# A two-layer transformer on one core: eviction of two jobs moved to ScalarE and GpSimd, first loads cut in two, scores issued in runs of three pairs

### What does this kernel compute?

```python
# layer 0
mod = silu(c) @ ada_w.T + ada_b            # shifts, scales, gates
h = LN(x) * (1 + scale_msa) + shift_msa
q, k, v = h @ qkv_w.T + qkv_b              # 16 heads of 16
a = where(mask_q & mask_k, q @ k.T * 16 ** -0.5, -1e9)
x = x + gate_msa * ((softmax(a) @ v) @ proj_w.T + proj_b)
h = LN(x) * (1 + scale_mlp) + shift_mlp
x = x + gate_mlp * (gelu(h @ fc1_w.T + fc1_b) @ fc2_w.T + fc2_b)
# layer 1: no mask, no MLP
h = gamma * (LN(x) * ln_g + ln_b) + beta   # gamma, beta from c
h1 = x + (softmax(q @ k.T) / 16 @ v) @ Wp.T + bp
out = gamma * (LN(h1) * ln_g + ln_b) + beta + h1
```

### What does the change do?

Three things. First, `v` and `rows` (value rows; gates in row form) are taken out of PSUM by ScalarE without their bias, and GpSimd adds the bias and does the arithmetic that follows, instead of all on VectorE; this holds for every unit. Second, the beginning: GpSimd fills and masks wait until the second normalisation of x is done; the first load of queries and keys is cut in two, and the first half of the first item's maxima waits for its own half alone; the jobs `qk` 1 and 3 stand ahead of `v`, `mod` and `rows` and no longer at the end. Third, in even steps the second `st` stands ahead of `pv`, and the second `sm` behind the dense work; odd steps stay.

```diff
@@ schedule()
     side += [("kload", 0, 2), ("qload", 0, 2), ("kload", 0, 3), ("qload", 0, 3)]
+    side += [e for j in (1, 3) for _, es in job("qk", 0, j) for e in es]
     side += [e for tp in range(4) for _, es in job("v", 0, tp) for e in es]
     side += [e for _, es in job("mod", 1) for e in es]
     side += [e for n in range(2) for b in range(B) for _, es in job("rows", n, b) for e in es]
-    side += [e for j in (1, 3) for _, es in job("qk", 0, j) for e in es]
...
         plan += [("st", u, i, s, 0), *maxima(ahead, 0)]
+        if now % 2 == 0:
+            plan.append(("st", u, i, s, 1))
         if now >= DEEP - 1:
             before = now - (DEEP - 1)
             plan.append(("pv", before // STEPS, before // KT % ITEMS, before % KT))
...
-        plan += [("st", u, i, s, 1), *maxima(ahead, 1)]
+        if now % 2:
+            plan += [("st", u, i, s, 1), *maxima(ahead, 1)]
...
         plan += dense(now)
+        if now % 2 == 0:
+            plan += maxima(ahead, 1)
@@ taker(e)
-    if kind in ("mod", "rows", "v", "proj", "fc2"):
+    if kind in ("mod", "proj", "fc2"):
         return "dve"
@@ SyncE
+            def load_first():
+                wait_stored(("qk", 0, 5))
+                sp.wait_ge(ones_set[0], 1)
+                for t in range(TILES):
+                    rows_ = slice(t * HALF, t * HALF + ROW_MASK)
+                    sp.dma_start(qd[0][rows_, 0, :], q_rows[0, 0, 0, :, t * PAIRS, :]).then_inc(half_loaded, 16)
+                    sp.dma_start(kd[0][rows_, 0, :], k_rows[0, 0, :, t * PAIRS, :]).then_inc(half_loaded, 16)
+                sp.wait_ge(mask_stored, 16)
+                ... (two mask rows, also half_loaded)
@@ TensorE, sm(e)
-                if m == 0:
-                    pe.wait_ge(k_loaded[g], keys(u))
+                if u + i + m == 0:
+                    pe.wait_ge(half_loaded, 16 * (2 * TILES + 2))
+                if m == (0 if u + i else 2 * TQ):
+                    pe.wait_ge(k_loaded[g], keys(u, g))
                     pe.wait_ge(q_loaded[g], queries(u, i))
@@ ScalarE
+            def rows_(e):
+                act.activation(gate[:, b, n, :], bank_[:, 0:C], ACT.Identity).then_inc(job_act, 1)
+            def v(e):
+                act.activation(va[u % 2][:, 2 * tp:2 * tp + 2, :, 0:HD], bank_.rearrange(...), ACT.Identity).then_inc(job_act, 1)
@@ GpSimd
+            def rows_(e):
+                link(pool.tensor_tensor(g, g, R[("gate_msa", "gate_mlp", "gamma", "beta")[n]], ALU.add))
+                ... (the products that VectorE did)
+            def v(e):
+                pool.tensor_tensor(mine, mine, bias, ALU.add).then_inc(v_done, 1)
...
-                if e == ("xn", 0, 0, 0):
+                if e == ("xn", 0, 0, 1):
+                    pool.wait_ge(xn_done, 8)
                     quarter(0, 0)
+                    ones(0)
                     mask_()
-                    ones(0)
```

More of the change, by code:

```diff
@@ L439, in build @@
         rows_done = sem("rows_done")
+        v_done = sem("v_done")
+        half_loaded = sem("half_loaded")
         job_full = sem("job_full")
@@ L478, in build @@
         block = ctx.enter_context(nc.Block())
+        R = {n: row[:, k, :] for k, n in enumerate(ROWS_KEPT)} | {n: row_first[:, k, :] for k, n in enumerate(ROWS_FIRST)}
         def item(u, i):
@@ L485, in queries, with keys @@
             n = u * QH + i // GROUPS + 1
-            return 16 * (TILES * n + min(n, B * QH))
-        def keys(u):
-            return 16 * (TILES * (u + 1) + min(u + 1, B + 1))
+            return 16 * (TILES * n + min(n, B * QH) - (i % GROUPS == 0))
+        def keys(u, g):
+            return 16 * (TILES * (u + 1) + min(u + 1, B + 1) - (g == 0))
         def banks(e):
@@ L564, in store_parts @@
                         sp.wait_ge(q_loaded[g], queries(u - 2, ITEMS - 1))
-                        sp.wait_ge(k_loaded[g], keys(u - 2))
+                        sp.wait_ge(k_loaded[g], keys(u - 2, g))
                 sp.wait_ge(parts_done[k], (n + 1) // 2)
@@ L585, in read_scores @@
                     sp.wait_ge(mx_full, counts[("sm", u, i, 2 * KT - 1)])
+            def load_first():
[6 more added lines that the diff above has]
+                sp.wait_ge(mask_stored, 16)
+                sp.dma_start(qd[0][ROW_MASK:P:HALF, :, :], mask_rows[0:1, 0:1, 0:QW].to_broadcast([TILES, PAIRS, QW])).then_inc(half_loaded, 16)
+                sp.dma_start(kd[0][ROW_MASK:P:HALF, :, :], mask_rows[0:1, 1:2, :].to_broadcast([TILES, PAIRS, N])).then_inc(half_loaded, 16)
             def load_keys(u, g):
@@ L591, in load_keys @@
                     sp.wait_ge(ones_set[g], 1)
+                if u + g == 0:
+                    for t in range(TILES):
+                        sp.dma_start(kd[0][t * HALF:t * HALF + ROW_MASK, 1, :], k_rows[0, 0, :, t * PAIRS + 1, :]).then_inc(k_loaded[0], 16)
+                    return
                 for t in range(TILES):
@@ L602, in load_queries @@
                 read_scores(*divmod(item(u, i) - GROUPS, ITEMS))
+                if u + i == 0:
+                    for t in range(TILES):
+                        sp.dma_start(qd[0][t * HALF:t * HALF + ROW_MASK, 1, :], q_rows[0, 0, 0, :, t * PAIRS + 1, :]).then_inc(q_loaded[0], 16)
+                    return
                 for t in range(TILES):
@@ L668, in _ @@
                 elif e[0] == "kload":
+                    if e == ("kload", 0, 0):
+                        load_first()
                     load_keys(e[1], e[2])
@@ L765, in pv @@
                 if i == 0:
-                    job_taken(pe, ("v", u, s // 2))
+                    pe.wait_ge(v_done, counts[("v", u, s // 2)])
                 if s == 0:
@@ L866, in qk @@
                 act.activation(qf[:, (n - 1) % 2, :], bank_, ACT.Identity, bias=col[:, c0:c0 + 1]).then_inc(job_act, 1)
+            def rows_(e):
+                _, n, b, _ = e
+                bank_ = job_ready(act, e[:-1])
+                act.activation(gate[:, b, n, :], bank_[:, 0:C], ACT.Identity).then_inc(job_act, 1)
+            def v(e):
+                _, u, tp, _ = e
+                bank_ = job_ready(act, e[:-1])
+                if u > 1:
+                    act.wait_ge(pv_done, counts[("pv", u - 2, ITEMS - 1, KT - 1)])
+                act.activation(va[u % 2][:, 2 * tp:2 * tp + 2, :, 0:HD], bank_.rearrange("p (t h d) -> p t h d", t=2, h=H),
+                               ACT.Identity).then_inc(job_act, 1)
             def mstore(e):
@@ L927, in tanh @@
                 act.activation(g, g, ACT.Tanh, scale=GELU_SCALE).then_inc(tanh_done, 1)
-            does = dict(lnT=lnT, mstore=mstore, st=st, evac=evac, fc1=fc1, tanh=tanh)
+            does = dict(lnT=lnT, rows=rows_, v=v, mstore=mstore, st=st, evac=evac, fc1=fc1, tanh=tanh)
             for e in plan:
@@ L949, in link @@
                 dve.wait_ge(dve_self, own[0])
-            R = {n: row[:, k, :] for k, n in enumerate(ROWS_KEPT)} | {n: row_first[:, k, :] for k, n in enumerate(ROWS_FIRST)}
             def silu():
@@ L983, in mod @@
                     dve.tensor_tensor(l1c[:, 2:4, :], l1c[:, 2:4, :], modc[:, 10:12, :], ALU.add).then_inc(modulation_done, 1)
[L985 to L1006, removed]
             def stats(e):
@@ L1062, in split @@
                 dve.tensor_tensor(parts[:, k, 1, :], f, parts[:, k, 0, :], ALU.subtract).then_inc(parts_done[k], 1)
[L1064 to L1076, removed]
             def sm(e):
@@ L1115, in residual @@
                 if u < B:
+                    if k + t0 == 0:
+                        dve.wait_ge(rows_done, 1)
                     g = gate[:, u % B, k:k + 1, :].to_broadcast([P, many, C])
@@ L1161, in _ @@
             first = dict(silu=silu, mask=mask_)
-            does = dict(mod=mod, rows=rows_, stats=stats, xn=xn_, v=v, sm=sm, neg=neg, mrow=mrow_, orec=orec, fin=fin, gelu=gelu)
+            does = dict(mod=mod, stats=stats, xn=xn_, sm=sm, neg=neg, mrow=mrow_, orec=orec, fin=fin, gelu=gelu)
             for e in plan:
@@ L1209, in ones @@
                 pool.memset(ks[g][:, :, :].bitcast(F32), 1.0).then_inc(ones_set[g], 1)
+            def rows_(e):
+                e = e[:-1]
+                _, n, b = e
+                job_taken(pool, e)
+                pool.wait_ge(row_in, 16 * len(ROWV))
+                g = gate[:, b, n, :]
+                link(pool.tensor_tensor(g, g, R[("gate_msa", "gate_mlp", "gamma", "beta")[n]], ALU.add))
+                if n < 2:
+                    link(pool.tensor_tensor(gbias[:, b, n, :], g, R[("proj0", "fc2")[n]], ALU.mult))
+                if n == 1:
+                    link(pool.tensor_scalar(g, g, 0.5, 0.0, ALU.mult, ALU.add))
+                if n == 3:
+                    link(pool.tensor_tensor(R["gamma"], gate[:, b, 2, :], R["ln_b"], ALU.mult))
+                    link(pool.tensor_tensor(g, g, R["gamma"], ALU.add))
+                    i = pool.tensor_tensor(gate[:, b, 2, :], gate[:, b, 2, :], R["ln_g"], ALU.mult)
+                    if b == B - 1:
```

(15 more changed lines are left out.)

### What does the profiler show before the change?

One profiled execution on the slowest core, in us unless ns is written; L12 is line 12 of the kernel. 1 busy time (PEld: TensorE's weight loads), 2 busy tenths in 40 slices (PEclk: granted clock), 3 DMA queues, 4 the chain that ended last, 5 costly groups with the idle time before them and its releaser, 6 DMA issues.

```text
span 1079.5 us, 16372 instructions
## 1 busy us (share of the span) xinstructions
PE 946.8 (88%) x5256; PEld 416.7 (39%) x5256; DVE 802.0 (74%) x1467; ACT 653.1 (60%) x1266; POOL 229.6 (21%) x310
## 2 busy tenths in 40 slices
PE   7597797999999899998999989999898989989982
PEld 5363232333444344443344433444333323333321
DVE  6387784889766787667786677766778989999722
ACT  1001564677667566676666766577576767767790
POOL 7101332200322322123222223122121100010011
PEclk8777798999899999999999999899999989999996
DMA  6872046413122350011522225000044333111010
GB/s 196 219 190 60 2 113 188 118 32 64 23 47 52 70 131 9 25 23 26 134 47 57 51 54 126 26 22 27 13 105 89 64 71 75 27 47 32 16 40 30
DMA packets 53316, 73.93 MB, mean 68 GB/s; under 512 B 23037, under 2 KB 30591, under 8 KB 51695
## 3 DMA queue, kind: packets, MB, share of 16 engines
q1 hardware_dynamic: 46142, 69.47, 27.5%
q10 hardware_dynamic: 7092, 3.43, 1.2%
HBM read 40.33 MB, written 28.07 MB: 63 GB/s over the span
## 4 chain that ended last, share of the span: by engine, by line
PE 57%; ACT 12%; DVE 11%; SPq 7%; issue 7%; DMA 4%; POOL 2%; ACTq 1%; POOLq 0%; DVEq 0%
PE acc L774 16%; PE single L758 10%; PE single L744 10%; ACT prob L895 8%; PE single L799 6%; PE single L812 6%; DVE mx L1083 5%; SPq L572 4%; PE single L718 3%; PE single L786 2%; PE single L730 2%; DMA qs<-max_rows 2%; ACT gi L919 1%; PE single L708 1%; ACT ge L920 1%
## 5 line engine op out<-in xcount | busy, mean ns | idle before, releaser
L1083 DVE TENSOR_REDUCE mx<-single 128x1 f32<-128x512 f32 x1024 | 645.9, 683 | 189.6 <-PE single L744 179.6
L895 ACT ACTIVATE prob<-single 128x512 f32<-128x512 f32 x1024 | 539.0, 614 | 282.6 <-PE single L758 282.4
L758 PE MATMUL single<-qs,ks 51*128 51x512 f32 x1024 | 250.9, 489 | 44.4 <-DVE mx L1083 26.9
L774 PE MATMUL acc<-prob,va 128*17 128x512 f32 x2048 | 277.8, 615 | 3.1 <-ACT oraw L906 1.8
L744 PE MATMUL single<-ks,qs 49*128 49x512 f32 x1024 | 228.3, 444 | 54.9 <-ACT prob L895 37.4
L758 PEld LDWEIGHTS single<-qs,ks 51*128 51x128 f32 x1024 | 98.8, 189 | 334.5 <-ACT prob L895 128.3
L744 PEld LDWEIGHTS single<-ks,qs 49*128 49x128 f32 x1024 | 101.9, 194 | 124.4 <-ACT prob L895 76.8
L718 PE MATMUL single<-hT,wqkv 128*128 128x512 f32 x128 | 67.0, 655 | 2.5 <-ACT hT L856 2.5
L774 PEld LDWEIGHTS acc<-prob,va 128*17 128x17 f32 x2048 | 34.1, 96 | 85.0 <-issue 51.6
L1257 POOL TENSOR_SCALAR mpart<-negm 128x16 fp32r<-128x16 f32 x32 | 6.5, 204 | 277.4 <-DVE negm L1090 277.4
L799 PE MATMUL single<-hT,wfc 128*128 128x256 f32 x256 | 63.8, 392 | 0.0
(11 more groups left out here) (78 smaller groups left out, 548.3 us busy)
## 6 DMA issues: line engine op xcount, KB each, us to landing
ks<-k_rows SPq DMA_DIRECT2D x32, 384.0 KB
qs<-q_rows SPq DMA_DIRECT2D x64, 192.0 KB
q_rows<-parts SPq DMA_DIRECT2D x93, 128.0 KB, 2.4
k_rows<-parts SPq DMA_DIRECT2D x90, 128.0 KB, 2.4
oT<-oraw SPq DMA_DIRECT2D x128, 32.0 KB, 2.0
osum<-sum_rows SPq DMA_DIRECT2D x32, 128.0 KB
xs<-in_x SPq DMA_DIRECT2D x4, 512.0 KB, 9.7
rec<-oraw SPq DMA_DIRECT2D x128, 2.0 KB, 1.7
```

What stands on the lines that cost most here:

```text
L758: mm = pe.matmul(to[t], ks[g][rows, h, s * P:(s + 1) * P], qs[g][rows, h, :], start=True, stop=True)
L774: mm = pe.matmul(acc[h * CW:h * CW + VW, :], va[u % 2][:, s, i % GROUPS * HG + h, :], prob[:, (n - 1) % DEEP, k, :], start=(s == 0), stop= ...
L895: act.activation(prob[:, step % DEEP, h * TILES + t, :], banks(e)[t], ACT.Exp).then_inc(exp_done, 1)
L1083: dve.tensor_reduce(mx[:, item(u, i) % 2, t, h * TQ + qt, kh:kh + 1], banks(e)[t], AX.X, ALU.max).then_inc(mx_out, 1)
```

### How long did it take before?

| | |
|---|---|
| median of 3 runs | 1078.14 us (1077.59 to 1082.12) |
| profiled execution | 1081.57 us, span 1079.5 us |
| TensorE matmul busy | 946.8 us, 88% |
| VectorE busy | 802.0 us, 74% |
| ScalarE busy | 653.1 us, 60% |
| GpSimd busy | 229.6 us, 21% |
| mean granted TensorE clock | 0.941 |

### What was predicted before the run?

The prediction took TensorE to set the pace from about 110 us to the end of the last unit, with only the last third leaning on VectorE. It summed 1078 - 11 (beginning) - 3 (steps) = 1064 us, range 1048 to 1077.

### Did it help?

Slower: a run takes 0.9% more time than it did.

The changed kernel takes 1090.22 us (median of 4 runs, 1085.65 to 1093.33), the kernel before 1077.87 us on the same chip: ratio 1.009, 95% interval 1.0053 to 1.0126 (a ratio of runs, not of these two medians). The profiled execution took 1087.45 us, span 1085.6 us, mean granted clock 0.935. The change made the kernel about 1% slower, where 1.3% faster was forecast.

A forecast was written before the change was run, and what follows sets the result against it.

The forecast's parts named there:

- the beginning: Start of the kernel: earlier first load, rows of maxima and 15 leading steps together save about 11 us.
- the steps: New order of score pairs: 7 us gained from fewer runs, 4 us lost to waits, net 3 us gained.
- the first maxima: Start of the kernel, after 11.71 us of idle TensorE: the halved first load saves an estimated 3 us.
- 6.3 us wait for the maxima's rows: Before the first exponent scores: moving the last two query jobs forward removes this wait, counted as gone.
- the stretch between: The 15 leading steps: taking value rows and gates off VectorE gives 2 us, TensorE being nearly full.
- The gain of a longer run: Pairs of steps: four runs become three, 0.09 us saved in each of 80, 7 us.
- the price of the banks: Runs of three pairs want six of seven banks; `sm` waits on ScalarE, 37.4 us, grow a tenth, 4 us.
- The forecast's own way to the other side: Longer runs find no free banks; `sm` waits on ScalarE grow two thirds, 25 us: 1092 us; slower by over 0.5%: 0.09.

### Why was the prediction wrong?

It forecast 1064 us as 1078 less 11 us for the beginning and 3 us net for the steps; the kernel took 1090 us. The main cause: the new order of the steps costs 21 us (1090.2 against 1069.2 us with the old order put back and all else kept), at two places. Where the MLP runs, TensorE waits for a bank, 20 times 0.99 us; with that bank freed earlier the kernel takes 1077.4 us. At the normalisations VectorE's maxima come too late; with the old order there as well it takes 1066.5 us. The beginning gains only 9 to 10 us.

The beginning came out as forecast, in part by luck. Eleven us were forecast; the profiles show 10.4 us at the end of the first item (142.52 us before, 132.09 after), and with the beginning and the moved evictions alone the kernel took 1069.2 us, a ratio of 0.9899. The parts were sized otherwise and made up for each other: the first maxima came 1.4 us earlier, not 3; of the 6.3 us wait for the maxima's rows 1.6 us stayed; and the stretch between, for which 2 us were allowed, gave 5.7 us.

The gain of a longer run was right in kind and too small. A run is a row of score pairs without other matmuls between; the gain was put at 0.09 us for each run saved, from the gap between the last pair and `pv`, the product with V. In the traces pairs start 0.34 us (first), 0.24 us (inside) and 0.33 us (last) apart, so that both ends of a run cost about 0.1 us, 0.19 together. The Trainium skill, "TensorEngine Tiling (Array Packing)", section "Key Properties", says that a change of tiling mode drains TensorE, and these gaps agree with it. With the MLP bank freed earlier, the two-step MLP block takes 8.82 us against 8.9 to 9.3 before.

The step that failed is the price of the banks. The prediction saw that a run of three pairs wants six of seven banks, looked at the wait already there (the scores for the maxima, `sm`, waiting for ScalarE's exponents, 37.4 us) and allowed a tenth more, 4 us. That wait fell, to 3.2 us. The new wait was another: while the MLP runs, its second product `fc2` keeps one bank open and its first, `fc1`, has just filled one, so five are free for a run that wants six, and its third pair must wait until `fc1`'s bank has been read. This took 0.99 us in each of 20 blocks of two MLP steps and made such a block 9.54 us in place of 8.9 to 9.3. It was a matter of counting, and the kernel's text had the numbers. With that bank freed by two passes of ScalarE in place of four, and as many operations, the kernel took 1077.4 us in place of 1090.2: 13 us.

The second cause was missing altogether. The change puts the second `sm` of an even step behind the dense work, and VectorE takes its work in the plan's order. Where the dense work is a projection with residuals and statistics, VectorE idled 1.80 us for TensorE (0.63 before), then did some 5 us of residuals and statistics, and only then took the maxima, six in 3.68 us where there had been four in 2.48, that free the banks. TensorE waited 2.37 us (1.93 before) and then started five pairs only 0.60 us apart, with VectorE busy throughout; before, two pairs stood there. Such blocks of two steps took 12.08 us (10.64 before). With the old order in just the 11 even steps that hold statistics the kernel took 1082.7 us (7.5 us less), and with the bank freed earlier as well 1066.5 us, against 1077.4 with the bank alone: 11 us. It doesn't help to let VectorE alone take its work in the old order, in all even steps, while TensorE writes the scores late: that kernel took 1104.8 us.

Which of the two is larger depends on the count. Freeing the bank gave more (13 us against 7.5 to 11). But by the profiles' blocks the MLP lost 7.5 us to the new order (227.5 against 220.0 us) and the normalisations 9.6 (121.1 against 111.5), since the bank's wait also ate the gain of the longer runs. A smaller loss in the last 52 steps (137 to 141 us in the new order, 134 and 135 in the old) no run touched.

The forecast's own way to the other side, 1092 us by longer runs that find no free banks, came true in time, though not through the wait that it named. All outcomes slower by over 0.5% together were given 0.09.

The clock doesn't explain the longer blocks at the normalisations. From the end of the wait to the next `pv` the granted clock was 0.50 in the first of them and 0.94 in the last (windows: length, busy us of PE, PEld, DVE, ACT, POOL, granted clock, DMA):

```profile
262.88:265.99 3.11, 3.11 (x10) 1.55 (x10) 3.11 (x7) 2.17 (x4) 0.51 (x1) 0.50 0.00 0
...
690.17:693.12 2.95, 2.56 (x10) 1.04 (x10) 2.95 (x6) 2.17 (x4) 0.51 (x1) 0.94 0.00 0
```

The two blocks took 12.07 and 11.91 us, and all four before took 10.6 to 10.9. What the clock costs behind these blocks, and over the whole kernel, stays open. The mean clock of the changed kernel's runs was 0.935, with the old order put back 0.947. The ten runs of the kernel with the 11 steps in the old order got shorter by about 0.65 us for each 0.001 of mean clock (0.931: 1087.78 us, 0.949: 1074.95 us); by that, an estimate, up to 8 of the 21 us go along with the clock. No run held the clock apart. The bank's 13 us don't come from it: with the bank freed the mean clock was 0.9325, no higher than the change's.

### What carries over to other kernels?

Before lengthening a run of matmuls, count the buffers at its fullest moment: those that the run wants, those held open by an accumulation, and those just filled by the work ahead of it. A wait that is already in the profile is no measure for the wait that a new order makes. And whatever moves on the producing engine moves in the queue of every in-order consumer: look at what long work it now stands behind.

### What did the runs show of the hardware?

- A run of pairs (two matmuls of 64 rows beside each other) between other matmuls costs about 0.19 us more than its pairs inside a longer run (starts 0.34, 0.24, 0.33 us apart); three runs in place of four gave 0.27 us in an MLP block once the waits are taken off on both sides (9.29 - 0.47 = 8.82 before, 9.54 - 0.99 = 8.55 after).
- ScalarE's four passes over 128x256 took 1.56 us with all four from PSUM and 1.59 us with two from SBUF (0.84 us for the two from PSUM, then 0.72); the order decides when the bank is free.
- In the 6.9 us behind the eight waits of 1.93 us at normalisations TensorE's granted clock was 0.50, 0.54, four times 0.75 and twice 1.00 before; behind the eight of 2.3 us after it was 0.52 to 0.61 six times and 0.75 twice. In the 8 us that end with each wait it was 0.99 or 1.00. So waits of about 2 us in otherwise busy work were followed by stretches at 1.2 GHz in 14 of 16 places. The Trainium skill, "TensorE: Matmul & The Clock Gate", section "What's actually happening", says that activity releases the throttle and idling brings it back; the trace agrees in these 14 places.
